# A message-passing layer on one core: order of counting, packing and products within the slots of its first pass

## The edit

In the first pass, the products run on through the boundary slots; the chunks are spread singly (4 or 5 a slot, for 4 or 6); DVE clears a buffer one slot later, and only the 17th chunk's copy waits for that (the first 16 chunks write columns ahead of the cleared ones), while the first chunk's copy waits itself until the buffer is free. PE's packs stand directly behind the slot's first count, and the pieces of the product are spread between the counts; where a product begins, the second count comes ahead of it. ACT loads the places of a slot's packs at the start of the slot, one load for one or two packs. The clearing of a packing buffer is cut into four parts, issued 15, 12, 9 and 6 packs ahead of its run, for one part 3 packs ahead. PE's order is that of the second pass too; a slot without counts has its packs ahead of all its pieces there.

```diff
     def place_build(plan, number, start, slots):
-        for i, part in enumerate(spread(TILE_CHUNKS // 2, slots)):
-            plan.onehots[start + i] = [(number * TILE_CHUNKS + q, BUILT[number], q)
-                                       for pair in part for q in (2 * pair, 2 * pair + 1)]
+        for i, part in enumerate(spread(TILE_CHUNKS, slots)):
+            plan.onehots[start + i] = [(number * TILE_CHUNKS + q, BUILT[number], q) for q in part]
...
-                plan.clears[at[t]] = t
+                plan.clears[at[t] + 1] = t
...
-            slots_of = LAST_PRODUCT if t == len(KEPT) - 1 else at[t + 2] - at[t + 1] - 1
+            slots_of = LAST_PRODUCT if t == len(KEPT) - 1 else at[t + 2] - at[t + 1]
...
                 if q == 0:
+                    wait_buffer_free(act, BUILT.index(tile))
+                if q == LAST_BEFORE_CLEAR + 1:
                     act.wait_ge(cleared, BUILT.index(tile) + 1)
...
-            def zero_packed(run):
-                if run >= 2:
+            def zero_packed(run, part):
+                if run >= 2 and part == 0:
                     act.wait_ge(attr_stored[run % 2], 16 * (run // 2))
                     act.wait_ge(packed_read, run - 1)
-                nc.scalar.copy(packed_T[:, run % 2, :], zeros[0:RF, 0:1].to_broadcast([RF, WIDE])
+                cols = slice(part * WIDE // ZERO_PARTS, (part + 1) * WIDE // ZERO_PARTS)
+                nc.scalar.copy(packed_T[:, run % 2, cols], zeros[0:RF, 0:1].to_broadcast([RF, WIDE // ZERO_PARTS])
                                ).then_inc(packed_zero, 1)
+            def zero_behind(q):
+
+                for part in range(ZERO_PARTS):
+                    run, rest = divmod(q + 3 + 3 * (ZERO_PARTS - part), SUPER_GROUPS)
+                    if 2 <= run < SUPERS and rest == 0:
+                        zero_packed(run, part)
+            def packed_places(batch):
+                if not batch:
+                    return {}
+                _, at = nc.values_load_multi_w_load_instructions(
+                    pack_at[0:1, batch[0] * CHUNKS:(batch[-1] + 1) * CHUNKS], engines=[ACTIVATION],
...
-            def pack_out(q, batch):
+            def pack_out(q, batch, at):
                 act.wait_ge(packed, batch[-1] + 1)
                 run = q // SUPER_GROUPS
-                act.wait_ge(packed_zero, run + 1)
-                _, at = nc.values_load_multi_w_load_instructions(
-                    pack_at[0:1, q * CHUNKS:(q + 1) * CHUNKS], engines=[ACTIVATION],
...
+                act.wait_ge(packed_zero, ZERO_PARTS * (run + 1))
...
                         counted = list(zip(counted, chunk_columns(counted)))
+                        places = packed_places(packs)
...
                         counted = plan.onehots.get(n - 1, [])
-                        half = (len(counted) + 1) // 2
                         pieces = plan.products.get(n, [])
-                        third = len(pieces) // 3
+                        begins = bool(pieces) and pieces[0][1] == 0
+                        shares = spread(len(pieces), max(1, len(counted) - begins))
...
                         for chunk in counted[0:1]:
                             count_chunk(*chunk)
-                        for piece in pieces[:third]:
-                            multiply(c, *piece)
                         for q in packs:
                             pack(q, packs)
-                        for chunk in counted[1:half]:
-                            count_chunk(*chunk)
-                        for piece in pieces[third:2 * third]:
-                            multiply(c, *piece)
-                        for chunk in counted[half:half + 1]:
-                            count_chunk(*chunk)
-                        for piece in pieces[2 * third:]:
-                            multiply(c, *piece)
-                        for chunk in counted[half + 1:]:
-                            count_chunk(*chunk)
+                        if begins:
+                            for chunk in counted[1:2]:
+                                count_chunk(*chunk)
+                        for i, share in enumerate(shares):
+                            for k in share:
+                                multiply(c, *pieces[k])
+                            for chunk in counted[1 + begins + i:2 + begins + i]:
+                                count_chunk(*chunk)
```

More of the change, by code:

```diff
@@ L43 @@
 CLEAR = 184
+LAST_BEFORE_CLEAR = 15
+ZERO_PARTS = 4
 HIGH = 50
@@ L121, in gnn_kernel @@
     FRONT = TILES // 2 + 1
+    assert LAST_BEFORE_CLEAR * (SPAN - 1) + SPAN - 1 <= CLEAR and WIDE % ZERO_PARTS == 0
     assert F == P and NG == 2 * HALF == SLOTS * ITERS and NB == PARTS * BP and ITERS % 2 == 0
@@ L1290, in fast_path @@
                         for q in packs:
-                            pack_out(q, packs)
+                            pack_out(q, packs, places[q])
                         for chunk, column in counted[1:]:
@@ L1296, in fast_path @@
                         for q in packs:
-                            run, rest = divmod(q + 3, SUPER_GROUPS)
-                            if 2 <= run < SUPERS and rest == 0:
-                                zero_packed(run)
+                            zero_behind(q)
                         if c == 1 and n < PARTS:
@@ L1305, in fast_path @@
                                 act.wait_ge(parts_ready, 2 * PARTS)
-                            zero_packed(n - PARTS)
+                            for part in range(ZERO_PARTS):
+                                zero_packed(n - PARTS, part)
                     if c == 1:
                         for batch in batches(plan.packs.get(SLOT_COUNT[1], [])):
+                            places = packed_places(batch)
                             for q in batch:
-                                pack_out(q, batch)
-                                run, rest = divmod(q + 3, SUPER_GROUPS)
-                                if 2 <= run < SUPERS and rest == 0:
-                                    zero_packed(run)
+                                pack_out(q, batch, places[q])
+                                zero_behind(q)
                 if update_at(PLAN[2], SLOT_COUNT[2] - 1) is not None:
```

17 lines of the change are left out of this document (10 added, 7 removed).

## The program it belongs to

```python
# x: 6250 x 128 nodes; src, dst: 106250 edges, dst sorted; attr: 106250 x 64
h = relu(layernorm(x))
for W in (W1, W2):                       # two graph convolutions
    h = segment_sum((h @ W)[src] * norm[:, None], dst) + b
x = x + h
h = relu(layernorm(x)) @ lin1_w          # then a filtered message passing
filt = (silu(attr @ mlp_w1 + b1) @ mlp_w2 + b2) * cutoff(edge_weight)[:, None]
agg = segment_sum(h[src] * filt, dst) / count
out = x + silu(agg @ lin2_w + lin2_b) @ lin_w + lin_b
```

## Where the time went without the edit

| | us |
|---|---|
| median of 3 runs | 1447.9 (1447.07 to 1450.71) |
| profiled execution, its own time | 1446.59 |
| span of its instructions | 1444.8 |
| PE busy | 1255.1 (87%) |
| POOL busy | 1026.1 (71%) |
| DVE busy | 925.3 (64%) |
| ACT busy | 581.5 (40%) |

### Profiler output for the unedited kernel

The page is one execution under the profiler, slowest core; times in us unless marked ns, Lnnn a source line. Parts: engine busy times, 40 slices in busy tenths (PEclk is TensorE's granted clock), DMA queues, the critical chain, the costliest instruction groups (busy, mean ns, idle before and its releaser), DMA issues.

```text
span 1444.8 us, 36575 instructions
## 1 busy us (share of the span) xinstructions
PE 1255.1 (87%) x12469; PEld 1089.4 (75%) x12470; DVE 925.3 (64%) x3249; ACT 581.5 (40%) x1265; POOL 1026.1 (71%) x1039
## 2 busy tenths in 40 slices
PE   5368898899988988899499999999998598999896
PEld 2256788888887877788389999999998366767674
DVE  8977676787767775686435566656555445556564
ACT  6667565656656555655014313313310111212121
POOL 9777777766776766566577777777677477777773
PEclk9957999999999999999799999999999598979997
DMA  5356666667666666567768878878867524535542
GB/s 136 96 144 182 182 188 199 177 188 204 198 192 203 195 190 182 173 181 218 243 167 250 264 197 251 255 198 251 245 187 207 134 72 116 112 91 126 116 98 60
DMA packets 260404, 255.29 MB, mean 177 GB/s; under 512 B 136277, under 2 KB 217866, under 8 KB 259319
## 3 DMA queue, kind: packets, MB, share of 16 engines
q1 hardware_dynamic: 217335, 165.00, 39.4%
q0 software_dynamic: 42880, 87.88, 23.0%
HBM read 182.45 MB, written 70.31 MB: 175 GB/s over the span
## 4 chain that ended last, share of the span: by engine, by line
PE 53%; POOL 17%; issue 9%; DVE 7%; ACT 7%; DMA 3%; ACTq 3%; SPq 0%; DVEq 0%; POOLq 0%
PE ps_product L2125 26%; POOL ring_parts L1067 17%; PE ps_pack L2099 9%; PE ps_banks L2081 8%; ACT adjacency L1217 4%; PE ps_banks L2063 3%; ACTq L1247 2%; ACT packed_T L1253 2%; DMA ring_parts<-node_table,packed_src 1%; PE ps_pack L2107 1%; DMA edge_in<-in_edge_attr_dram 1%; DVE z_nodes L1430 1%; PE ps_banks L2059 1%; DVE code_onehot L1607 1%; PE ps_node L2135 1%
## 5 line engine op out<-in xcount | busy, mean ns | idle before, releaser
L2125 PE MATMUL ps_product<-adjacency,table_parts 128*128 128x232 bf16 x4704 | 542.6, 265 | 4.7 <-ACT adjacency L1217 4.0
L1067 POOL DMA_INDIRECT ring_parts<-node_table_parts,src_idx x384 | 388.1, 1011 | 168.1 <-issue 121.3
L1067 POOL DMA_INDIRECT ring_parts<-node_table,src_idx x384 | 378.0, 984 | 145.7 <-issue 112.8
L2125 PEld LDWEIGHTS ps_product<-adjacency,table_parts 128*128 128x128 bf16 x4704 | 458.0, 99 | 18.4 <-issue 8.3
L1217 ACT CAST adjacency<-ps_banks 128x550 f32 x504 | 336.8, 668 | 169.4 <-PE ps_banks L2081 113.8
L2081 PE MATMUL ps_banks<-code_onehot,lo_onehot 128*128 128x400 bf16 (+2 forms) x1494 | 234.1, 268 | 52.4 <-ACT adjacency L1217 49.0
L1067 POOL DMA_INDIRECT ring_parts<-node_table,packed_src x216 | 205.4, 951 | 82.2 <-issue 65.0
L1607 DVE TENSOR_SCALAR code_onehot<-code_iota,code_T 128x600 bf16<-128x600 bf16 x504 | 185.4, 390 | 114.9 <-PE ps_banks L2081 111.0
L1253 ACT COPY packed_T<-ps_pack 67x96 f32 x416 | 97.9, 235 | 361.7 <-PE ps_pack L2099 307.8
L2081 PEld LDWEIGHTS ps_banks<-code_onehot,lo_onehot 128*128 128x128 bf16 x1494 | 147.7, 116 | 103.1 <-issue 46.7
L2099 PE MATMUL ps_pack<-pack_onehot,edge_in 128*67 128x96 f32 x1664 | 170.6, 252 | 14.1 <-ACT packed_T L1253 6.2
(11 more groups left out here) (282 smaller groups left out, 1356.6 us busy)
## 6 DMA issues: line engine op xcount, KB each, us to landing
kept_tiles<-adjacency SPq DMA_DIRECT2D x98, 406.0 KB
adjacency<-kept_tiles SPq DMA_DIRECT2D x98, 406.0 KB
edge_in<-in_edge_attr_dram SPq DMA_DIRECT2D x207, 128.0 KB
packed_attr<-packed_T SPq DMA_DIRECT2D x8, 864.0 KB, 7.0
adjacency<-packed_attr SPq DMA_DIRECT2D x6, 1152.0 KB, 9.1
ring_parts<-node_table,src_idx POOLq DMA_INDIRECT x384
ring_parts<-node_table_parts,src_idx POOLq DMA_INDIRECT x384
node_table_parts<-table_parts SPq DMA_DIRECT2D x7, 672.0 KB, 3.7
```

The source lines that it names most:

```text
L1067: gps.indirect_dma_start(to, None, rows, bass.IndirectOffsetOnAxis(index, 0)).then_inc(gathered[s], 16)
L2125: product = mm(ps_product[:, 0:COLS], table_parts[:, k, part, :], adjacency[:, buffer_of(c, tile), k, :], start=(k == 0 and part == 0), st ...
```

## Forecast, written ahead of the run

The first pass was taken as bound by a shuttle between PE's counts and ACT's copies, PE full between stalls. Holes -40, clock -4, POOL +4, second pass +1.5 sum to -38.5 us, forecasting 1409 us, range 1395 to 1431.

## On the chip

Run time went down by 3.4%.

The changed kernel takes 1402.3 us (median; 1400.32 to 1404.49), the kernel before, run beside it, 1449.3 us (1447.07 to 1458.62): a ratio of 0.966 with the interval 0.962 to 0.971, faster by 47 us. The forecast was 1409 us with a range of 1395 to 1431.

What follows compares the result with a forecast made beforehand.

Steps and rivals of the forecast that it cites:

- The bound and its place: First pass, 133 to 677 us: PE nearest its limit, 53.9 us of holes, 47.6 ahead of counts; second pass without holes.
- The holes: First pass, PE: 14 us of the 53.9 us of holes stay, so -40 us, with ends 0 and -54.
- the five-count slots with two packs: First pass, PE: 11 such slots still wait 0.55 us each for ACT's copy, 6 us staying.
- The 2 us for late matrices from DVE: First pass: packs that come earlier in PE's slot may wait for DVE, 2 us of holes staying.
- The clock: First pass, PE: a quarter of some 16 us lost to the lower clock returns, -4 us, ends 0 and -16.
- POOL: First pass: PE and POOL then run at nearly the same pace; +4 us for meeting, between 0 and +15.
- the clock comes back as well: Rival, first pass: the clock returns and PE runs ahead to POOL's limit, -46.8 + 1.5, 1403 us; chance 0.10.
- The gathers as a heavier bound: Rival, first pass: gathers lengthen beside a busier DVE, costing 22 us more; 1424 us; chance 0.15.
- ACT as the pace: Rival, first pass: ACT's copies bunch in more slots, half the holes stay; 1422 us; chance 0.15.
- The second pass: Its first slot: 12 matmuls move behind the pack that waits for its load, +1.5 us; otherwise nothing.
- The end of the first pass: Last window added follows the pace of the last gathers, freed by PE's sums; only shifts, to about 662 us.
- Boundary slots and clearings: First pass: boundary slots lose their stall; 16 quarter clearings cost 3 us, against 4 stalls of up to 3 us.

Runs made afterwards that it cites:

- the build-up: Kernel before with only PE's new order and places loaded at the slot's start: together 1412.6 us; order alone 1440.0; places alone 1428.5.
- DVE's old clearing: Changed kernel, but DVE clears a buffer in the slot where its last product still runs, and the first chunk's copy waits for it: 1401.8 us.
- pairs: Changed kernel with chunks placed in pairs as before (slots of 4 and 6 chunks): 1400.3 us.
- light products: Changed kernel whose first pass leaves the middle of the node table's three parts out of its products: 1396.2 us, one execution.
- order and places: Kernel before with only PE's new order and the packs' places loaded at the slot's start: 1412.6 us.
- the places alone: Kernel before with only the packs' places loaded at the slot's start: 1428.5 us.

## Afterwards

### Why the prediction was right, and where its terms were off

**The bound and its place** were right: PE in the first pass, the wait ahead of its counts, next to nothing in the second pass. So were two of the causes named for it: the late pack and the register load behind its wait carry 37.7 of the 47 us, by the build-up.

**The holes: forecast -40, measured -28.7** (54.3 to 25.6 us). I let 14 us stay, and 12 ahead of the counts, where 20.5 stayed. By PE's slots, the five-count slots with two packs kept 11.7 (forecast 6), the slots in which a product begins 2.7 (3), and 11.2 us are in slots that I had at nothing, 2.4 of them ahead of one window's sum at 432.07 for whose wait the profile names no releaser. The 2 us for late matrices from DVE are some 1.0 ahead of the counts and 1.1 ahead of the windows' sums. Of the 11.7, 5.6 us stand behind one long register load (below); without it that term was right.

**The stalls' tails: not counted, 6.7 us.** A run of matmuls seems to end 0.16 us after the next could begin (402.58 + 1.05 against 403.47 in the earlier trace rows); each stall that goes takes such a tail of "busy" time with it. PE's stalls in the stretch fell from 100 to 58, 42 x 0.16 = 6.7 us, an estimate. With the clock below it makes 15.2 of the 16.3 us by which PE's busy time fell.

**The clock: forecast -4, measured -8.5.** By the trace's record of the granted clock, PE ran 27.3 us of the stretch at the half clock before and 10.2 after; half of the difference of 17.1 is time. It was within the ends I gave (0 and -16; the 16 came from the rounded 0.97, and 13.7 us were there to have). The Trainium skill's rule ("TensorE: Matmul & The Clock Gate", Part 1), by which idleness brings the throttle back, agrees in direction; but the run with DVE's old clearing has 27.1 us of holes and only 3.4 us at half clock, so the sum of the holes does not set it. What PE did before the falls says more. The fall in the earlier trace rows, in a stretch without a hole, began 3 us after the first of 27 tiny matmuls by which PE turns three rows of a packed run. The changed kernel has the same in its second pass, where PE is never idle. The timelines of PE, before and after:

```profile
564.48 1.86 PE L2107 MATMUL ps_pack<-ident,packed_T 3*128 3x3 f32 x27
...
909.99 1.82 PE L2127 MATMUL ps_pack<-ident,packed_T 3*128 3x3 f32 x27
...
912.35 5.40 PE L2145 MATMUL ps_product<-adjacency,table_parts 128*128 128x232 bf16 x36
```

The record has the half clock from 567.8 to 571.2 and from 912.6 to 916.0; the product's matmuls start 0.193 us apart there for 0.099 around it. In the run with DVE's old clearing the one fall of the stretch, at 327.4, and the next one, at 631.2, each came 3 to 4 us after the start of such a turning. Not each turning is followed by a fall, and other falls follow a stall, as the one at 540.5 in the changed kernel, right behind 4.63 us of waiting.

Together -28.7 - 6.7 - 8.5 = -43.9, against 44.2 measured to slot 102.

**POOL: forecast +4.** This is the term whose meaning I missed. In PE's account above it has no place of its own. PE came down nearly to POOL's pace, as the rival "the clock comes back as well" had it (1403 us, chance 0.10), and from there POOL sets the time: holes of 18 to 62 us on PE (pairs, light products) end the stretch within 629.9 and 625.7. Its remaining wait for PE is 7.5 us, and the light products give back 6.7. The true floor, POOL's 46.8 us of waiting, was in the earlier trace rows and in the forecast, but as a cap; each of PE's holes was priced as if it had to be paid.

**How near the number came** is in part luck. Against the profiled executions the forecast was 1408.1 and the measured time 1403.8, 4.3 us less. 11.3 us more of the holes stayed than I forecast, and the tails and the clock together gave 11.2 us that I had not counted; what is left over is the +4 for POOL. The other 2.4 of the 6.7 us between 1409 and 1402.3 are only where the profiled executions lie beside their medians.

**The gathers as a heavier bound** (1424 us) did not come: their mean rose from 1012 to 1025 ns with DVE busy 77% of the stretch for 71%; in the third pass it is 954 ns for 952. The Trainium skill's rule on the shared port ("SBUF — State Buffer", "SBUF: two separate sides") has the same sign here; the size is 13 ns x 366 = 4.8 us. But DVE's share does not order the runs: the gathers took 1007 ns with order and places and 1002 with the places alone, both under the 1012 of before, beside a DVE that is busy for 75% and 74% of the stretch. That DVE is the cause is not shown.

**ACT as the pace** (1422 us) did not come either: without its own loads ACT still waits some 46 us for PE's counts (87.1 - 40.6).

**The second pass: forecast +1.5,** measured +1.0 (422.9 to 423.9 us from its first to its last window; its first pack waits 6.46 us for its load, for 3.96). **The end of the first pass** I had only shifting; from slot 102 to the last window it takes 27.8 us for 25.2. The ring has less in store, for the window of slot 100 is added 13.2 us after its last gather was issued, 18.4 before; the granted clock is lower too (0.63 from 632 to 660 us, for 0.71 from 677 to 702), and the two were not parted. **The third pass** I had only shifting as well; it is 2.2 us shorter (302.7 to 300.5 us from the second pass's last window), for a reason that stays open.

**Boundary slots and clearings** had a place of their own in the forecast; undone singly they are worth some 3 us and nothing.

### What to carry to other kernels

When a wait circles between engines (PE counts, ACT copies, PE counts again), shorten all that stands in the circle at once: two edits that each gave 9 and 21 us gave 38 together. Before adding up holes on one engine, read how long the next engine waits for it: that is about the most the edit can return (46.8 us here, and 44 came), and once it is used up, holes cost nothing that shows and further repairs show nothing. Test that by leaving out some of the first engine's work.

### What the runs showed of the hardware that was not expected

A load of registers on ACT is not always short. Loads by source line, duration in ns, min/median/max: the packs' places and the counts' columns after, and the counts' columns before:

```profile
L1266 ACTq TENSOR_LOAD <-pack_at x163: 305/312/2081, 123.5 to 1046.5; - x163
...
L1215 ACTq TENSOR_LOAD <-chunk_at x138: 307/570/5371, 85.9 to 991.0; - x138
...
L1205 ACTq TENSOR_LOAD <-chunk_at x138: 303/496/2630, 86.1 to 1033.6; - x138
```

In the earlier trace rows, the places alone, the longest was 1.32 us; the columns had one of 2.63 before. The one of 5.37 us started at 531.7, a second of 1.85 us at 537.1, and ACT and PE stood behind them; the timelines of ACT, PE and POOL there, each cut to its longest wait:

```profile
539.15 0.80 ACT L1229 CAST adjacency<-ps_banks 128x550 f32 x1 [6.76 <-issue]
...
540.09 0.46 PE L2101 MATMUL ps_banks<-code_onehot,lo_onehot 128*128 128x400 bf16 x3 [4.63 <-ACT adjacency L1229]
...
547.13 0.94 POOL L1077 DMA_INDIRECT ring_parts<-node_table_parts,src_idx  x1 [3.63 <-PE ps_banks L2083]
```

That 3.63 us is half of all that POOL still waits for PE. It is no chance either: the load of 5.37 us is the 85th of the 138 loads of columns, and the 85th takes 1.9 to 5.4 us in 11 of the 14 traces of this study (3.78 us without the boundary products, 4.69 with light products; 0.77 in the kernel before). The 27th takes 1.9 to 4.2 us in all 14, 2.63 in the kernel before. So the long loads go with a place in the program. The profile calls the idle time before such a load's successor "issue", so it is found only in ACT's own queue. What makes them long stays open.
